# Expert tiles: quarter loads four tiles ahead and in front of the weight loads, turns behind product and splits

### Which function is being tuned?

```python
shared = _silu_mul(x @ shared_gate_up.T, SI) @ shared_down.T        # SI = 1408
shared = shared * jax.nn.sigmoid(x @ shared_gate_vec.T)
def step(acc, ew):
    w_gu, w_d, cw = ew                                              # 704 x 512, 512 x 352, weights of the top 4
    h = _silu_mul(x @ w_gu.T, I)                                    # I = 352
    return (acc + h @ w_d.T * cw[:, None], None)
sparse, _ = jax.lax.scan(step, acc0, (expert_gate_up, expert_down, combine.T))
return (shared + sparse).reshape(orig_shape)
```

### What was edited?

SP loads the quarters of tile n+4 in step n instead of those of n+2, and four tiles' quarters are asked for ahead of the stage. There are still two buffers, so the load of tile n+4 waits for the turn of tile n+2. The loads of the expert weights are issued one step later than before: the down chunks of step n-2 and the gate and up chunks of step n-1, behind the quarters. At the end SP waits for the loads that nobody reads. DVE turns the quarters of tile n+2 behind `middle(n)` (the product, with the splits where a step has some), not ahead of it. PE's gate multiply of tile n waits for silu of tile n-1, which reads the bank it writes, not for the product of n-1.

```diff
--- before.py
+++ after.py
@@ -67,6 +67,7 @@
 ROWS_B = TILES - ROWS_A
 FILL = 4
 TAB_TILES = 12
+AHEAD = 4
 
 ABOVE, BELOW = 3.0e38, -3.0e38
 PAD = TILES // 2
@@ -464,20 +465,26 @@
                     load_slot_quarters(1, 1)
                     for n in range(0, SLOT_COLS, TAB_TILES):
                         load_slot_tab(n)
+            for n in range(2, AHEAD):
+                load_slot_quarters(n, n % 2)
             load_unit(walked(sp, NEXT_AT, SLOT_TILES + 1), 1)
             for t in range(TILES - GROUP, TILES):
                 store_out(t)
 
             def expert_step(n, b):
 
-                load_slot_quarters(n + 2, b)
+                load_slot_quarters(n + AHEAD, b)
+                if not isinstance(n, int):
+                    with sp.If(walked(sp, LOAD_AT, n - 2) > 0):
+                        load_unit(walked(sp, NEXT_AT, n - 2), walked(sp, UNIT_AT, n - 2) + 2, DN_CHUNKS)
                 if not isinstance(n, int) or n > 0:
                     with sp.If(walked(sp, LOAD_AT, n - 1) > 0):
-                        load_unit(walked(sp, NEXT_AT, n - 1), walked(sp, UNIT_AT, n - 1) + 2, DN_CHUNKS)
-                with sp.If(walked(sp, LOAD_AT, n) > 0):
-                    load_unit(walked(sp, NEXT_AT, n), walked(sp, UNIT_AT, n) + 2, GU_CHUNKS)
-
-            expert_steps(sp, expert_step)
+                        load_unit(walked(sp, NEXT_AT, n - 1), walked(sp, UNIT_AT, n - 1) + 2, GU_CHUNKS)
+
+            tiles = expert_steps(sp, expert_step)
+            for b in range(2):
+                sp.wait_ge(equarters_in[b], (tiles // 2 + AHEAD // 2) * (KC * 16))
+                alone(sp)
 
 
         @block.scalar
@@ -1200,8 +1207,8 @@
                 if not isinstance(n, int) or n > 0:
                     at_low(n - 1)
                 ht_low(n + 1, (b + 1) % 2)
+                middle(n)
                 turn_quarters(n + 2, b)
-                middle(n)
 
             def first_part(n, unit):
                 split_lo(GU_CHUNKS[:1], unit)
@@ -1414,7 +1421,7 @@
                 if not isinstance(n, int):
                     down(n - 2, b, pe.snap(buffer_of(walked(pe, UNIT_AT, n - 2))))
                 pe.wait_ge(ehtlo_done, n + 1)
-                at_least(pe, eprod_done, n)
+                at_least(pe, esilu_done, n)
                 pe.wait_ge(lo_done, chunks)
                 up_or_gate(n, b, now, I, ps_g, egate_done)
                 if isinstance(n, int) and n == 1:
```

### What did one profiled run look like?

One profiled execution on the slowest core, in us unless ns is written; L12 is line 12 of the kernel. 1 busy time (PEld: TensorE's weight loads), 2 busy tenths in 40 slices (PEclk: granted clock), 3 DMA queues, 4 the chain that ended last, 5 costly groups with the idle time before them and its releaser, 6 DMA issues.

```text
span 997.8 us, 20641 instructions
## 1 busy us (share of the span) xinstructions
PE 882.9 (88%) x4308; PEld 762.1 (76%) x4309; DVE 536.7 (54%) x1004; ACT 396.7 (40%) x699; POOL 233.0 (23%) x248
## 2 busy tenths in 40 slices
PE   6999999999999999788797788797787798779995
PEld 4888888888888888677786777687776687678884
DVE  7888886589744554444443444444443444453542
ACT  3656744342433442342442442342442443343331
POOL 0110000007774000022231222222222222222232
PEclk9999999999999999898898898999999998899998
DMA  6879699839889480555545554655654654654443
GB/s 244 327 279 307 244 316 313 315 115 359 311 303 312 143 190 34 148 121 102 140 92 132 139 120 87 146 121 106 140 114 106 136 125 95 146 121 105 83 81 46
DMA packets 113768, 171.21 MB, mean 172 GB/s; under 512 B 22784, under 2 KB 66816, under 8 KB 113728
## 3 DMA queue, kind: packets, MB, share of 16 engines
q1 hardware_dynamic: 92144, 109.86, 37.2%
q0 software_dynamic: 21296, 60.37, 24.7%
q10 hardware_dynamic: 288, 0.52, 0.2%
HBM read 101.96 MB, written 68.75 MB: 171 GB/s over the span
## 4 chain that ended last, share of the span: by engine, by line
PE 57%; DMA 10%; issue 10%; SPq 7%; DVE 7%; DVEq 4%; ACTq 3%; ACT 2%; POOL 0%; POOLq 0%
PE ps_gu L1252 10%; PE ps_gu L1253 10%; PE ps_gu L1254 10%; DMA quarters<-sorted_rows 10%; PE ps_sy L1252 6%; PE ps_sy L1254 6%; PE ps_sy L1253 6%; SPq L403 4%; DVE weights L889 3%; DVEq L284 3%; PE ps_tr L1252 2%; SPq L374 2%; PE ps_tr L1254 2%; PE ps_tr L1253 2%; ACTq L284 2%
## 5 line engine op out<-in xcount | busy, mean ns | idle before, releaser
L1510 POOL DMA_INDIRECT out_rows<-y_ring,scatter_row x72 | 116.7, 1621 | 449.8 <-issue 372.1
L1252 PE MATMUL ps_tr<-weights,ht_hi 128*128 x288 | 108.0, 375 | 90.9 <-DVE act_buf L1195 90.7
L1189 DVE TENSOR_TENSOR at_lo<-ps_gu,at_hi 128x384 fp32r<-128x384 f32 x72 | 40.1, 557 | 230.1 <-ACT at_hi L655 230.0
L1252 PEld LDWEIGHTS ps_tr<-weights,ht_hi 128*128 128x128 f32 x288 | 61.6, 214 | 111.3 <-issue 109.6
L1252 PE MATMUL ps_gu<-sht,wsh 128*128 128x512 f32 (+1 forms) x360 | 139.9, 389 | 1.5 <-DVE sht L830 1.5
L1254 PE MATMUL ps_gu<-sht,wsh 128*128 128x512 f32 (+1 forms) x360 | 138.9, 386 | 0.0
L1253 PE MATMUL ps_gu<-sht,wsh 128*128 128x512 f32 (+1 forms) x360 | 138.9, 386 | 0.0
L1057 DVE STREAM_TRANSPOSE ht_rows<-quarters 128x512 f32<-128x512 f32 x74 | 80.3, 1087 | 93.2 <-DMA quarters<-sorted_rows 93.2
L669 ACT ACTIVATE y_ring<-ps_sy,slot_tab 128x512 f32<-128x512 f32 x72 | 49.5, 687 | 185.7 <-PE ps_sy L1254 185.7
L1253 PE MATMUL ps_tr<-weights,ht_hi 128*128 x288 | 102.2, 355 | 0.0
L1254 PE MATMUL ps_tr<-weights,ht_lo 128*128 x288 | 102.2, 355 | 0.0
(11 more groups left out here) (192 smaller groups left out, 1661.9 us busy)
## 6 DMA issues: line engine op xcount, KB each, us to landing
sh_stage<-in_sh SPq DMA_DIRECT2D x44, 768.0 KB, 5.7
sorted_rows<-empty_row POOLq DMA_DIRECT2D x21, 1088.0 KB, 7.7
stage<-in_gu SPq DMA_DIRECT2D x64, 352.0 KB, 4.2
quarters<-sorted_rows SPq DMA_DIRECT2D x296, 64.0 KB
stage<-in_dn SPq DMA_DIRECT2D x32, 256.0 KB, 4.5
h_rows<-hn_ring SPq DMA_DIRECT2D x16, 256.0 KB, 6.2
hn_ring<-h_rows SPq DMA_DIRECT2D x48, 64.0 KB, 4.7
out_rows<-acc_first SPq DMA_DIRECT2D x12, 256.0 KB, 2.9
```

The costliest lines, as they stand in the source:

```text
L1189: v.tensor_tensor(at_lo[:, :], ps_at[:, 0:len(DOWN) * P], at_hi[:, :], ALU.subtract).then_inc(eatlo_done, 1)
L1252: pe.matmul(dst, lhs_hi, rhs_hi, start=start, stop=False)
L1510: pool.indirect_dma_start(out, bass.IndirectOffsetOnAxis(ap=scatter_row[:, b:b + 1], axis=0), y_ring[:, b, :], None, bounds_check=TOKENS + ...
```

### How long did it take before?

| | before |
|---|---|
| time, median of 3 | 1003.28 us (1003.23 to 1003.73) |
| profiled execution | 999.5 us, span 997.8 us |
| PE busy in the span | 882.9 us (88%) |
| DVE busy in the span | 536.7 us (54%) |
| ACT busy in the span | 396.7 us (40%) |
| POOL busy in the span | 233.0 us (23%) |
| share of `quarters<-sorted_rows` in the chain that ended last | 10% |

### What was expected?

It took the expert stage as bound by TensorE plus a recurring wait for the product behind late quarters. Pauses of 77.0 us plus about 20 us of clock, less about 12 us, net about 86 us: 917 us, range 895 to 950.

### What happened to the run time?

Run time went down by 12.6%.

The kernel now takes 876.88 us (876.50 to 877.18, 4 runs) against 1003.50 us before (1003.23 to 1003.78, 4 runs): a ratio of 0.8738, 95% interval 0.8723 to 0.8753. It is faster by 126.6 us, where 86 us were forecast.

The account below looks back on a forecast made before the run.

Parts of the forecast that it names:

- The gate's wait "only loosens": Expert stage, gate multiply: waiting for silu instead of the product was claimed only to loosen; no size of its own.
- The pauses, put at 77.0 us: Expert stage: TensorE idles 77.0 us for the product, 36 times; nearly all claimed to be on the path.
- The clock, put at 20 us: Expert stage: granted clock 0.94 expected to reach 0.98 without the pauses, 4% of 528 us, about 20 us.
- The charge of 12 us for new waits: Splitting steps: ACT's high part, at_hi and silu queue behind the turn, under 1 us for each of some 16 experts.
- The cross-check: Expert stage: 64 tiles of 8.25 us against a little-disturbed 6.74 us give a 97 us ceiling, so 86 is plausible.
- The way to the other side: Expert stage: late ht_hi, at_hi, silu and weights make waits of about 5 us at 16 experts, near 1008 us; slower 0.03.

### Why was the prediction right in direction and wrong in size?

**What bound the kernel: right.** The prediction read that in the expert stage the next tile's quarters were issued behind weight loads that wait for DVE's splits, that DVE waited for them ahead of the product, and TensorE for the product. That is the main cause of the outcome. With SyncE's part alone (quarters four tiles ahead and ahead of the weight loads) the kernel took 882.8 us, with DVE's part alone (turn behind the product) 896.2 us, with both and nothing else 876.1 us, where the kernel before took 1001.8 us on the same chip. TensorE's wait for the product went from 90.7 us to none in the kernel after. The two parts are two cuts of one link, not two gains: 119.0 and 105.7 us alone, 125.7 us together. With both in place, a pause put back by hand ahead of the product, without any late load, brought back 85.7 us.

**The gate's wait "only loosens": right.** Without it the pair of other parts took 876.1 us and the whole change 876.9 us; the two ratios to the kernel before are 0.8737 and 0.8738. Made alone it brought 22 us, about half of it in shorter idle time of TensorE and half in a higher clock (0.96 in the stage instead of 0.93).

**The pauses, put at 77.0 us: too small, by the stretch that was read.** The waits were read from 480 us and the tiles from 470 us on, but the stage begins at 398 us: it has 72 tiles and not 64, and 90.7 us of this wait. That is 13.7 us of the miss.

**The clock, put at 20 us: the step that failed.** The prediction took the granted clock from 0.94 to a guessed 0.98 over 528 us. It went from 0.93 to 1.00 over 593.1 us, which is 41.5 us (TensorE's busy time in the stage fell by 38.1 us, 494.7 to 456.6). The 21.5 us between the two are half of the 41 us by which the gain was under-forecast. There was no reason to stop at 0.98: ahead of the stage, where TensorE does not pause (376.2 us busy in 377.9), the kernel before already ran at 1.00, and inside the stage the low clock stood only behind long pauses, as its windows view shows, six microseconds from the end of a pause of 4.80, 1.00, 4.84 and 1.52 us:

```profile
601.80:607.80 6.00, 6.00 (x27) 5.93 (x28) 2.42 (x5) 0.85 (x2) 0.17 (x1) 0.67 0.84 188
611.09:617.09 6.00, 5.53 (x31) 5.07 (x32) 2.56 (x4) 1.50 (x4) 1.77 (x2) 1.00 0.59 112
636.96:642.96 6.00, 6.00 (x29) 5.94 (x30) 2.50 (x5) 0.85 (x2) 0.17 (x1) 0.76 0.86 188
646.31:652.31 6.00, 5.79 (x33) 5.28 (x34) 2.55 (x4) 1.27 (x3) 1.77 (x2) 1.00 0.61 114
```

That the pauses cause it was shown by putting them back: fifteen delays of DVE ahead of the product, with loads and turns left on time, made 57.4 us of pause, took the clock of the stage from 1.00 to 0.94, and cost 85.7 us (one run). Behind a pause of 4.80 us the granted clock is 0.50 for the next 3.9 us, and matmuls start 0.29 us apart there, against 0.16 us at the full clock. The Trainium skill, page "TensorE: Matmul & The Clock Gate", section "Part 1: The HAM clock gate", states that the effective clock is either 1.2 or 2.4 GHz and that activity releases the lower one. The trace agrees: 0.50 is the lower level, and the 0.67 and 0.76 over six microseconds are means of the two. In all, 15 long pauses brought low clocks worth 41.5 us by the granted clock, 4% of the 997.8 us span.

**The charge of 12 us for new waits: right in place, too large.** The prediction set 12 us against the gain for the turn that now ends a splitting step. New waits do stand there, ahead of the down multiply that follows: 15 of them, the first 1.78 us and the others 0.36 to 0.61 us. All waits ahead of the down multiply together are 10.3 us, but 5.3 us stood there before, so the net is 5 us, and 7 us of the miss.

**The sum.** In the prediction's own terms 13.7 + 21.5 + 7 = 42 us, against a miss of 41 us. The agreement is closer than these terms are good for: the clock has two digits (3 us over the stage), and it was low already inside some pauses (0.70 in the one of 4.80 us), so that a part is counted twice. TensorE's busy and idle time in the stage are a second account: idle time fell by 86.3 us (98.4 to 12.1) where 77 - 12 = 65 us were forecast, and busy time by 38.1 us where 20 us of clock were, 39 us more in sum.

**The cross-check gave false comfort.** The prediction took 97 us as a ceiling: 64 tiles of 8.25 us, each brought down to the 6.74 us of a tile that it called little disturbed. The kernel after runs its steady tiles in 6.25 us, as its chain of waits shows between the transposes of three tiles in a row (start us, us, what):

```profile
614.84 0.33 PE ps_gu L1397 x3
621.09 0.33 PE ps_gu L1397 x3
627.33 0.33 PE ps_gu L1397 x3
```

72 tiles at 8.24 - 6.25 us would have been a ceiling of 143 us. The tile taken as undisturbed held a wait of its own ahead of its down multiply (timeline of the kernel before: start us, us, what, idle time before it):

```profile
650.42 0.32 PE L1254 MATMUL ps_gu<-weights,ht_lo 128*128 x1
650.96 0.49 PE L1252 MATMUL ps_sy<-weights,at_hi 128*128 x1 [0.21 <-issue]
```

The second matmul starts 0.54 us behind the first, where 0.16 us is usual, so the tile bounded nothing.

**The way to the other side did not come.** It was that late weights and late `ht_hi` make new waits of about 5 us at 16 experts and a time near 1008 us (its own terms, 1003.3 - 77 + 80, give 1006). Weights issued a tile later cost nothing that shows: SyncE waits for no split any more, and the largest new wait of TensorE is 1.8 us long.

### What carries over to other kernels?

When one engine issues all loads in program order, put the loads that are needed soonest ahead of those whose wait is long; or put the consumer that may wait behind the work that others need. Either breaks such a chain, and making both brings little over one. Price a recurring pause of TensorE by its own length and by the clock behind it, about 2 to 3 us for each pause of 3.6 to 5.1 us here (28.3 us of busy time over 15 pauses put back, 41.5 us of granted clock over the 15 of the kernel before), and read the waits from the true start of a stage.

### What did the runs show of the hardware that was not expected?

The clock behind a pause does not follow its length alone. Read one by one, with the granted clock over the six microseconds behind each pause for the product. Besides the kernel before there are three more: the kernel with the new loads and the new place of the turn, in which DVE makes five or three extra turns ahead of the product in 15 steps, and the kernel before with nothing but TensorE's part, where the gate multiply waits for silu.

| kernel | pauses | length, us | behind them below 1.00 | clock there |
|---|---|---|---|---|
| before | 15 | 3.60 to 5.10 | 15 | 0.50 to 0.76 |
| before | 27 | 0.40 to 1.52 | 0 | 1.00 |
| five extra turns | 15 | 3.71 to 4.01 | 15 | 0.51 to 0.76 |
| three extra turns | 15 | 1.79 to 2.17 | 7 | 0.72 |
| gate's wait alone | 14 | 2.51 to 4.21 | 8 | 0.55 to 0.77 |
| gate's wait alone | 15 | 0.84 to 1.94 | 1 | 0.72 |

The 31 pauses of 3.6 us and more always brought the low clock and those up to 1.5 us never did. In between it is not the length that decides: near 2 us the low clock came behind 7 of 15 pauses in the kernel with three extra turns, with one of 1.80 us among the seven and two of 2.05 us among the others, and with the gate's wait alone it came behind one of 2.51 us and not behind one of 3.53 us. The kernel after has one case too: its longest wait ahead of a down multiply, 1.78 us, was followed by 0.72. So two pauses of equal length can cost differently, and what decides between them is open. The DMA traffic does not explain it: the fall came with the DMA share of the stage at 0.56 in the kernel with five extra turns, and the kernel after had that one fall only at 0.67.
